# Turning x1, x2 and the softmax by block transposes and DMAs, not on TensorE, in a decoder layer on one Trainium2 core

**Profile.** One profiled execution on the slowest core, in us unless ns is written; L12 is line 12 of the kernel. 1 busy time (PEld: TensorE's weight loads), 2 busy tenths in 40 slices (PEclk: granted clock), 3 DMA queues, 4 the chain that ended last, 5 costly groups with the idle time before them and its releaser, 6 DMA issues.

```text
span 708.0 us, 22382 instructions
## 1 busy us (share of the span) xinstructions
PE 675.6 (95%) x8778; PEld 587.5 (83%) x8778; DVE 542.5 (77%) x1324; ACT 491.2 (69%) x1232; POOL 400.7 (57%) x678
## 2 busy tenths in 40 slices
PE   4997899999999999999999999999999999999996
PEld 3676677888888988888898888889898888989896
DVE  2466886886868789686878978686887868798964
ACT  5686787867787686878768677876777787453431
POOL 1554556565656647465754746565474657574464
PEclk8698998999999999999999999999999999999999
DMA  4522100001001010100101010010101000000000
GB/s 144 155 35 68 38 29 9 25 2 41 10 18 32 19 32 2 41 10 18 33 18 33 2 41 11 18 33 18 33 2 41 9 19 18 18 17 9 9 17 30
DMA packets 24724, 20.42 MB, mean 29 GB/s; under 512 B 8543, under 2 KB 23212, under 8 KB 24620
## 3 DMA queue, kind: packets, MB, share of 16 engines
q1 hardware_dynamic: 24620, 19.00, 9.1%
HBM read 13.96 MB, written 4.19 MB: 26 GB/s over the span
## 4 chain that ended last, share of the span: by engine, by line
PE 81%; DVE 7%; ACT 5%; SPq 3%; issue 2%; POOL 1%; DMA 1%; POOLq 0%; DVEq 0%
PE bank L506 13%; PE bank L518 12%; PE bank L350 9%; PE bank L294 5%; PE bank L463 4%; PE bank L476 4%; PE bank L431 4%; PE bank L486 3%; PE bank L364 3%; SPq L1597 3%; PE bank L411 3%; PE bank L278 3%; PE bank L449 2%; PE bank L306 2%; PE bank L391 2%; PE bank L337 2%
## 5 line engine op out<-in xcount | busy, mean ns | idle before, releaser
L1409 POOL TENSOR_TENSOR P<-P,rc 128x308 f32<-128x308 f32 x128 | 90.7, 739 | 31.2 <-DVE rc L1178 31.2
L1378 POOL TENSOR_SCALAR st<-st 128x1 f32<-128x1 f32 x96 | 27.1, 282 | 142.6 <-DVE st L1114 142.6
L793 ACT ACTIVATE E<-bank 128x512 f32<-128x512 f32 x128 | 68.0, 599 | 33.9 <-PE bank L337 32.1
L1060 DVE TENSOR_TENSOR E<-bank,E 128x512 f32<-128x512 f32 x128 | 82.0, 682 | 11.2 <-PE bank L350 7.9
L1426 POOL CAST hh<-hr 128x512 fp32r<-128x512 f32 x64 | 39.9, 624 | 84.2 <-ACT hr L863 84.2
L1369 POOL TENSOR_SCALAR_AFFINE_SELECT E<-E 128x508 f32<-128x508 f32 x128 | 85.2, 691 | 0.0
L350 PEld LDWEIGHTS bank<-Cc,Bc 64*128 64x128 f32 x1024 | 65.5, 195 | 18.5 <-issue 10.8
L863 ACT ACTIVATE hr<-bank,b1c 128x256 f32<-128x256 f32 x128 | 58.9, 475 | 31.4 <-PE bank L506 29.2
L350 PE MATMUL bank<-Cc,Bc 64*128 64x128 f32 x1024 | 77.0, 292 | 3.0 <-DVE x L1110 0.8
L518 PE MATMUL bank<-w2h,hh 128*128 128x256 f32 x256 | 75.1, 293 | 0.6 <-DVE hl L1201 0.5
L518 PE MATMUL bank<-w2l,hh 128*128 128x256 f32 x256 | 71.7, 280 | 0.0
(11 more groups left out here) (117 smaller groups left out, 1881.6 us busy)
## 6 DMA issues: line engine op xcount, KB each, us to landing
xT<-in_xT SPq DMA_DIRECT2D x16, 256.0 KB, 3.2
xr<-in_x SPq DMA_DIRECT2D x32, 128.0 KB, 2.2
out<-res SPq DMA_DIRECT2D x32, 128.0 KB, 1.7
hr<-in_w SPq DMA_DIRECT2D x4, 512.0 KB, 4.0
RB<-DL SPq DMA_DIRECT2D x128, 4.0 KB
PT<-in_kvw SPq DMA_DIRECT2D x1, 512.0 KB
P<-in_ctxT SPq DMA_DIRECT2D x1, 308.0 KB
wbc<-in_wbc SPq DMA_DIRECT2D x1, 256.0 KB, 3.1
```

Of the source, the lines that this page charges most:

```text
L793: eng.activation(E[:, h % 4, r, :, :], b_diff[n, u, r][:, :].rearrange("p (h t) -> p h t", h=4), ACT.Exp).then_inc(decay_exp, 1)
L1060: eng.tensor_tensor(E[:, h % 4, r, :, :], b_g[n, u, r][:, :].rearrange("p (h t) -> p h t", h=4), E[:, h % 4, r, :, :], ALU.mult).then_inc( ...
L1409: eng.tensor_tensor(v, v, rc[:, n % 2, 4 * j:4 * j + 4].unsqueeze(2).to_broadcast([128, 4, S]), ALU.mult).then_inc(p_norm, 1)
```

**Starting point.**

- median of three runs: 710.22 us (709.35 to 710.38)
- the profiled execution: 709.73 us
- its span, first to last instruction: 708.0 us
- mean granted TensorE clock: 0.977 of full speed
- TensorE busy: 675.6 us (95%)
- VectorE, ScalarE, GpSimd busy: 542.5, 491.2, 400.7 us
- bytes moved by DMA: 20.42 MB, 29 GB/s in the mean

**Computes.**

```python
x = _layernorm(x + mamba2(x, ...))            # 16 heads of 16, state of 64
x = _layernorm(x + cross_attention(x, ctx))   # 16 heads of 16 over 77 context rows
x = _layernorm(x + ffn(x))                    # 256 -> 1024 -> 256, relu

# mamba2, per head:
A_ss = where(causal, exp(cum[i] - cum[j]), 0); G = Cm @ Bm.T
Y = (A_ss * G) @ X;  out = (gate * Y) @ W_out.T + b_out
# cross attention, per head:
attn = softmax(where(mask, -inf, q @ k.T * 0.25));  out = (attn @ v) @ proj_w + proj_b
```

**Patch.** No transposes of x1, x2 and P on TensorE. Each goes three ways now:

- VectorE's `transpose` turns 32x32 blocks within 32-partition bands (`x1_blocks`, `x2_blocks`, `p_blocks`, the last in two halves of eight heads). The turned x1 is written into `xr`, the turned x2 into the x1 buffer of its tile, the turned P into `TP`.
- SP writes each to DRAM in four DMAs, one for each band (`put_x1`, `put_x2`, `put_p`), so that the blocks land in transposed places, and reads it back in one DMA (`get_x1`, `get_x2`, `get_p`) into `tT`, `xu` and `PT`. Pieces are 64 numbers for x1 and x2 and 320 for P.
- New waits follow from the shared buffers: `load_resid` waits for the put of x1 two tiles earlier, the first LayerNorm (`ln1_stats`) for the put of x2 four tiles earlier, `soft_sub` for the transposes of the tile before, since P has one buffer now, and `p_blocks` for the put of the tile before.

Heads 0 to 7 and 8 to 15 get five blocks of P each, and V 16 blocks of two cuts per pair; a DMA of `stack_v` serves both halves of the heads, so that 12 do it, in four pieces among other work. `u_rest` and `h_low` move from VectorE to GpSimd. The loads at the start are merged into 12, five of which ScalarE issues, which also runs one Silu ahead of its work. The lists of all engines are new; the FFN of a group follows one group later than before.

```diff
-        P = sb("P", [128, 2, HS])
-        PT = sb("PT", [128, NBLK, 128])
+        P = sb("P", [128, 2, HP])
+        TP = sb("TP", [128, 4, NBLK, 32])
+        PT = sb("PT", [128, 4, NBLK, 32])
...
-            def x1_turn(n):
-                if not is_tile(n):
-                    return
-                bk = b_x1T[n] = banks.take(pe, x1T, n + 1)
-                pe.wait_ge(ln_out[0], n + 1)
-                for k in range(2):
-                    i = eng.transpose(bk[:, 128 * k:128 * k + 128], x1[:, n % 4, 128 * k:128 * k + 128], ident[:, :])
-                i.then_inc(x1T_pe, 1)
...
             def ln1_stats(n):
                 if not is_tile(n):
                     return
-                dve.wait_ge(ln_add[1], n - 3)
+                dve.wait_ge(x2_put[n % 2], 4 * DMA * (n // 2 - 1))
...
+            def x2_blocks(n):
+                if not is_tile(n):
+                    return
+                dve.wait_ge(ln_out[1], n + 1)
+                eng.transpose(x1[:, n % 4, :].rearrange("p (j a b) -> p a j b", j=4, a=2),
+                              x2[:, n % 5, :].rearrange("p (a j b) -> p a j b", j=4, a=2)).then_inc(x2_flip, 1)
...
+            def p_blocks(n, u):
+                if not is_tile(n):
+                    return
+                dve.wait_ge(p_zero, 1)
+                dve.wait_ge(v_mm, B)
+                if n:
+                    dve.wait_ge(p_put[(n - 1) % 2], 4 * DMA * ((n - 1) // 2 + 1))
+                dve.wait_ge(p_norm, 4 * n + 2 * u + 2)
+                eng.transpose(TP[:, :, 5 * u:5 * u + 5, :].rearrange("p j m b -> p m j b"),
+                              P[:, u, :].rearrange("p (m j b) -> p m j b", m=5, j=4)).then_inc(p_flip, 1)
...
+            def put_x1(n):
+                if not is_tile(n):
+                    return
+                sp.wait_ge(x1T, DMA * (n - 1))
+                sp.wait_ge(x1_flip, n + 1)
+                for i in range(4):
+                    eng.dma_start(d1[n % 2, :, :, i, :].rearrange("j a c -> a j c"),
+                                  xr[32 * i:32 * i + 32, n % 2, :].rearrange("p (j c) -> p j c", j=4)).then_inc(x1_put[n % 2], DMA)
+
+            def get_x1(n):
+                if not is_tile(n):
+                    return
+                sp.wait_ge(q_mm, n)
+                sp.wait_ge(x1_put[n % 2], 4 * DMA * (n // 2 + 1))
+                eng.dma_start(tT[:, :, :, :].rearrange("p i h b -> p (i h b)"),
+                              d1[n % 2].rearrange("j a i c -> (j a) (i c)")).then_inc(x1T, DMA)
...
+            def get_p(n):
+                if not is_tile(n):
+                    return
+                sp.wait_ge(v_mm, B)
+                sp.wait_ge(pv_mm, n)
+                sp.wait_ge(p_put[n % 2], 4 * DMA * (n // 2 + 1))
+                eng.dma_start(PT[:, :, :, :].rearrange("p i m b -> p (i m b)"),
+                              d3[n % 2].rearrange("j a i c -> (j a) (i c)")).then_inc(pT, DMA)
```

More of the change, by code:

```diff
@@ L470, in pv @@
                 bk = b_pv[n] = banks.take(pe, o_T, n + 1)
-                pe.wait_ge(v_stack, V_STACKS * DMA)
-                pe.wait_ge(pT_act, 2 * n + 2)
-                pe.wait_ge(pT_dve, n + 1)
-                for j, (p, m, begin, end) in enumerate(PV):
+                pe.wait_ge(v_stack, len(VP) * DMA)
+                pe.wait_ge(pT, DMA * (n + 1))
+                for j, p, m, end in PV:
                     w, q, h = blk_rows(m), p // 2, p % 2
-                    i = eng.matmul(bk[32 * q:32 * q + 32, 128 * h:128 * h + 128], vb[0:w, n // TPB, j, :], PT[0:w, m, :],
-                                   start=begin and h == 0, stop=end, skip_group_check=True)
+                    i = eng.matmul(bk[32 * q:32 * q + 32, 128 * h:128 * h + 128], vb[0:w, j, n // TPB, q // 2, :], PT[0:w, :, m, :],
+                                   start=p % 2 == 0 and not end, stop=end, skip_group_check=True)
                 i.then_inc(pv_mm, 1)
@@ L487, in attn_proj @@
                 i.then_inc(proj_mm, 1)
-            def x2_turn(n):
-                if not is_tile(n):
-                    return
-                bk = b_x2T[n] = banks.take(pe, u_lo, n + 1)
-                pe.wait_ge(ln_out[1], n + 1)
-                for k in range(2):
-                    i = eng.transpose(bk[:, 128 * k:128 * k + 128], x2[:, n % 5, 128 * k:128 * k + 128], ident[:, :])
-                i.then_inc(x2T_pe, 1)
             def ffn1(g, ms):
@@ L594, in _ @@
+            state_turn(1)
+            cum(4)
+            ecum(3)
+            inter(2)
+            state_in(2)
+            query(0)
+            ecum(4)
+            diff(3, 0)
+            score(0)
+            gate(2)
+            y(2)
+            diff(3, 1)
+            tok(5)
+            out_proj(2)
+            bc(2, 1)
+            state_in(3)
+            state_turn(2)
+            gmat(3, 0)
+            tok(6)
             query(1)
-            out_proj(2)
-            p_turn(0)
@@ new lines, in _ @@
+            for s in range(4, 17):
+                x_resid(2 * s - 2)
+                h_hi(s - 5, 1)
+                h_hi(s - 5, 2)
+                h_low(s - 5, 1)
+                decay(2 * s - 1, 0)
+                soft_norm(2 * s - 4, range(0, 2))
+                soft_norm(2 * s - 4, range(2, 4))
+                decay(2 * s - 1, 1)
+                h_low(s - 5, 2)
+                h_hi(s - 5, 3)
+                h_low(s - 5, 3)
+                u_rest(2 * s - 8)
+                x2_bias(2 * s - 7)
+                x2_bias(2 * s - 6)
+                ln1_rstd(2 * s - 2)
+                ln3_rstd(2 * s - 10)
+                x_resid(2 * s - 1)
+                decay(2 * s, 0)
+                u_rest(2 * s - 7)
+                ln2_rstd(2 * s - 5)
+                soft_norm(2 * s - 3, range(0, 2))
+                soft_norm(2 * s - 3, range(2, 4))
+                ln3_rstd(2 * s - 9)
+                decay(2 * s, 1)
+                x1_bias(2 * s - 2)
+                ln1_rstd(2 * s - 1)
+                h_hi(s - 4, 0)
+                h_low(s - 4, 0)
+                x1_bias(2 * s - 1)
@@ L1505, in _ @@
[L1505 to L1522 removed]
+            h_low(12, 3)
@@ L1523, in _ @@
+            u_rest(26)
+            ln3_rstd(24)
+            ln2_rstd(29)
+            u_rest(27)
+            soft_norm(31, range(0, 2))
+            soft_norm(31, range(2, 4))
+            h_hi(13, 0)
+            h_low(13, 0)
+            h_hi(13, 1)
+            h_low(13, 1)
+            h_hi(13, 2)
+            ln2_rstd(30)
+            h_hi(13, 3)
+            h_low(13, 2)
+            h_low(13, 3)
+            u_rest(28)
+            ln3_rstd(25)
+            u_rest(29)
             ln3_rstd(26)
-            soft_norm(31, range(0, 4))
+            x2_bias(29)
@@ new lines, in get_x2, with put_p @@
+            def get_x2(n):
+                if not is_tile(n):
+                    return
+                sp.wait_ge(u_lo, n)
+                sp.wait_ge(x2_put[n % 2], 4 * DMA * (n // 2 + 1))
+                eng.dma_start(xu[:, :, :, :].rearrange("p i h b -> p (i h b)"),
+                              d2[n % 2].rearrange("j a i c -> (j a) (i c)")).then_inc(x2T, DMA)
+            def put_p(n):
+                if not is_tile(n):
+                    return
+                sp.wait_ge(pT, DMA * (n - 1))
+                sp.wait_ge(p_flip, 2 * n + 2)
+                for i in range(4):
+                    eng.dma_start(d3[n % 2, :, :, i, :].rearrange("j a c -> a j c"),
+                                  TP[32 * i:32 * i + 32, :, :, :].rearrange("p j m b -> p j (m b)")).then_inc(p_put[n % 2], DMA)
```

1017 lines of the change are left out of this document (451 added, 566 removed).

**After the run.** The kernel now needs 2.6% less time.

The changed kernel takes 690.27 us (median of four runs, 688.95 to 696.33) against 710.30 us before (709.35 to 710.54): a ratio of 0.974, 95% interval 0.968 to 0.980. The forecast was 674.0 with a range of 648 to 708, so the sign and the range held, but the gain is 20 us and not 36. The profiled execution took 689.68 us, its span 687.9.

A forecast was written before the change was run, and what follows sets the result against it. TensorE's own instructions were taken to set the steady loop's pace. From 709.7 us, -59 (transposes), -5 (start), +5 (lag) and +13 (end) gave 664, and +10 for new waits gave 674 us, range 648 to 708.

The forecast's parts named there:

- What bounds the kernel: Steady loop: TensorE's own row of instructions sets the pace, 41.2 us a pair of tiles; busy 95% of the span.
- the tight wait: VectorE's first LayerNorm waits for x2's writes of four tiles earlier to land: 0.4 us a pair, 1.3 with dearer issues.
- The third rival's clock: TensorE's small waits in every pair lower the granted clock, mean 0.91 in the loop: about 715 us; chance 0.08.
- SP as the bound: First rival: SP's 24 issues a pair set the loop's pace, 44.5 us a pair at 1.35 each: about 740; chance 0.12.
- 664: Whole kernel: forecast time in us from the profiled 709.7 and the main terms, ahead of waits added in the loop.
- the -59: TensorE, all 32 tiles: transposes and one P.V block removed save 1.84 us a tile, -59 us, all on the path.
- The lag's +5: One more FFN group lies behind: a pair without FFN at about 30, 12 at the end, less 37.5: +5 us.
- the -5 for the fewer loads: Start: 12 V copies in four pieces and 12 loads instead of 31 save 5 us, bounds 0 and -11.
- the +13: End: x2's last DRAM trip and GpSimd's low parts of h in the last group not covered: +13 us, bounds 4 and 20.
- the new waits: Steady loop: 0.7 us in each of 14 pairs, +10 us in all, bounds 0 and 32.
- The bound named for being wrong: Steady loop: the prediction is wrong if a pair stays above 40 us, from SP's issues, a full VectorE or the clock.

The follow-up runs named there:

- both edits of the end: Changed kernel with low parts of h (groups 13 to 15) and u (tiles 28 to 31) on VectorE, x2 of those tiles turned on TensorE: 685.12 us.
- the run with eight writes: Changed kernel with each tile's softmax written to DRAM by 8 DMAs instead of 4, the same bytes: 695.52 us, one run.

**Why the prediction was right and wrong.**

**What bounds the kernel, right.** TensorE in the loop, before (30.2 us for 320 doubled transposes) and after (80.55 of 82 us).

**Its prices, right.** Block transposes 0.83 and 0.44 us (0.82 and 0.42 forecast), GpSimd 1.28 and 0.74, SP 24.0 us a pair (25), the tight wait 0.5 us a pair (0.4), a pair 37.7 us (37.5). The third rival's clock stayed at 1.00 in the loop. That GpSimd had to take the low parts was only implied by the forecast; it is worth 32 us in the order that was tried (722.1 without it).

**A rival's price, summed wrong.** For SP as the bound, 14 pairs of 44.5 us and not 37.5 are 98 us on top of 664, so about 760 and not 740. Neither the range nor a chance hangs on it.

**The sum by stretches.** The transposes of the kernel before lie unevenly: its trace has 54 of the 448 in the start, 312 in the loop, 82 in the end. So the -59 are -7, -41 and -11. The lag's +5 was 12 for FFN products at the end less 7 in the loop (some 2 of these 7 in the start, where the kernel before has 18 FFN matmuls and the changed one none). With that the forecast reads: start -5 - 7 = -12, loop -41 + 10 - 7 = -38, end -11 + 12 + 13 = +14, together -36. Measured: +4.2, -44.9, +20.6.

- *The start is the step that failed*, by some 16 us, about the whole miss. The words "all on the path, as long as TensorE stays last" were written over all 32 tiles, though the rows showed ahead of time that TensorE idles 1.8 to 3.8 us of each 20 between 60 and 120 us; and the -5 for the fewer loads, taken between 0 and -11, left no room for a loss. What the runs showed in its place: doubled transposes cost the start of the kernel before 0.8 us and not 3, which hints that most of the -7 was not on the path. The fewer loads brought nothing that can be seen; their merging made the first matmul 3.7 us late, of which a load of its own gave tile 0 back 2.3, and the copies of V now stand behind the write of x1. That load and rows(3) moved ahead together bring tile 8 back to where it was before, but rows(3) is a gain that lay open in either kernel and not a cause of the loss. What else holds the start stays open: cutting VectorE's transposes there gave 0.8 us.
- *The end was sized too small*, by 6 to 7 us. FFN work did move there as forecast: 528 matmuls of the FFN after tile 31's `cum_rest`, 432 before. The two mechanisms of the +13, the last trip of x2 and GpSimd's run of low parts, are there too, each 0 to 3 us alone and 6.3 with the other. They are half of that term: with both away the end is still 14.3 us longer than before, where the rest of the sum, -11 + 12, leaves 1. What the other 13 us are is open.
- *The loop was 7 us better*, mostly from the new waits: 0.7 us a pair was forecast, and the pair came out 0.2 above 37.5.

So the total lay in the range partly because a loop that came out better stood against an end that came out worse.

**The bound named for being wrong** (a pair above 40 us) was not passed; it watched the loop, and the miss was elsewhere.

**What to carry to other kernels.**

A saving per tile counts only where the engine that loses the work is the late one: count the removed instructions by stretch, and give the start and the end sums of their own with both signs. When two waits close a kernel, take both away in one run before calling either harmless. A merged load makes its first consumer wait for all of it (6.7 us here, for one column of 209.5 KB), and a queue that is kept in order wants the small urgent transfers ahead of the bulk (some 3 us here). Before a wait is called the cause of a loss, look for it in the kernel before.

**What the runs showed of the hardware.**

A VectorE block transpose of fp32 costs about 0.18 us and 1.01 ns for each element of a partition's row: 206 ns for 128x32, 438 for 128x256, 827 for 128x640. The Trainium skill (Vector Engine (DVE) Microarchitecture Reference, 3.8) has the transpose run at one element per cycle and lane; the slope would be that if a cycle is about 1 ns, and no run here shows the cycle. The fixed part was in the forecast too, since it went by passes of that length.

Much the same stretch of code can show another granted clock without a difference in time. From 20 to 40 us, in the changed kernel and in the one with both edits of the end:

```profile
20.00:40.00 20.00, 16.32 (x148) 11.77 (x142) 8.03 (x25) 15.07 (x37) 9.14 (x14) 0.60 0.16 50
```

```profile
20.00:40.00 20.00, 16.32 (x128) 11.69 (x124) 6.78 (x24) 14.48 (x36) 8.57 (x14) 1.00 0.16 50
```

A mean clock of 0.60 (a mix of the levels 1.2 and 2.4 GHz) and one of 1.00, the same 16.32 us busy, and tile 3 at 48.46 and 49.78 us: the lower granted clock was not the later kernel. In that stretch 16 products of G take 2.08 us in both kernels, where 32 take 2.06 in the loop at 1.00, so there the granted clock doesn't tell how long a matmul takes. In the end of the run with eight writes it did: 3.92 us at 0.57 for a block that takes 2.44 at 1.00. At the ends the granted clock differs from profile to profile (0.84 to 1.00 from 620 to 640 us), and the totals of the changed kernel spread over 7 us, those of before beside them over 1.2 and in the other comparisons over 4.3 at most.
